# Adaptive-norm transformer layer on eight cores: projections laid one product a step, softmax guard per 512 queries, half of the values made in the first stage

## Chip, cores and metric

The kernel runs on the eight NeuronCores of one Trainium2 chip. Every core takes one of eight batch elements (2048 tokens of 1024 features) and runs the same program; the cores exchange nothing. The metric is device time in microseconds of the slowest core. The engines are named as in the profile: PE is TensorE, with PEld its weight loads, DVE is VectorE, ACT is ScalarE, POOL is GpSimd, and SP is SyncE, which here issues DMAs. A "q" behind a name (SPq) is the engine's sequencer.

## What is computed

For each batch element, with layer norms over the features:

```python
mod = (silu(c) @ wmod).reshape(6, D)             # sa, ca, ga, sb, cb, gb
ga, gb = sign(ga) * max(|ga|, .25), sign(gb) * max(|gb|, .25)
h = layernorm(x) * (1 + ca) + sa
y = layernorm(h) * ln_gamma + ln_beta
q, k, v = y @ Wq, y @ Wk, y @ Wv                 # 16 heads of 64
x = x + ga * (softmax(q k^T / 8) v @ Wo)
h = layernorm(x) * (1 + cb) + sb
a = 127 / max(|h|)                               # per token
x = x + gb * (round(h * a) / a @ W_ternary + bias)
```

W_ternary is unpacked from two-bit codes. Sizes: 2048 tokens, 1024 features.

## The kernel before

The program is written engine by engine, each with its own instruction list. Every engine works through its list in order, and semaphores tie the lists together.

**First stage** (to about 182 us). SP loads `wmod` for `sa` and `ca`, then `x`. Sixteen tiles of 128 tokens pass two layer norms on DVE, ACT and POOL, in iterations `it` of two tiles, and are transposed by DMA into `x2T`. When 512 tokens (a block b) are there, PE projects the keys and the queries of pair 0 for them, then the values of the first four pairs (four tiles of 128 tokens, eight products each, banks 2 to 5); ACT copies the values into `vt0` at `it` 6, 8, 10 and 12.

**Attention.** A pair is two heads; eight pairs, each with 64 steps: step s has pair p = s // 64 and r = s % 64. A step is 128 keys of both key halves against 512 queries. In PE's loop step s waits for `s_exp` (s+1), issues the score matmuls of step s+2 (`qk`, L774, L775, two banks that alternate), the two value matmuls (`pv`, L784) and a "filler". ACT's part of a step is one exponential of 128x1024 scores, whose bias `negB` is the guard: minus an upper bound on the scores, from the largest norms of queries and keys of the pair. Banks 4 and 5 hold the output of a head and 512 queries; DVE copies it out in `head_out` every 8 steps (two copies), and after every second one halves of a reciprocal (`recip`, at r = 2, 3; 19, 20; 46, 47; 57, 58) and the product (`normalise`) follow.

**Fillers.** Meanwhile PE projects the next pair. Two blocks of 512 tokens at a time go to banks 6 and 7, two products a step over eight steps (`QUP`, `pair_of_units`), for queries and keys in 32 steps. At r = 36 to 43 come eight matmuls of ones with the squares of q and k (`sq`, made by DVE) which give norms; DVE takes their maxima (`nmax`, L609), makes `gpr` at r = 44, ACT takes its root (Ln, then Exp) after the exponential of r = 46 and DVE writes `negB` at r = 49. In pairs 0 to 3 two more blocks of steps (`VUP`, r = 46 to 62, two products a step) make the values of the second four pairs, into `vt1`. SP copies each pair's q and k to the other partition half (`swap`, `swap_k`).

**Modulation and weights.** In pairs 4, 6 and 7 SP loads rows of `wmod` (`mod_load`, two buffers `wst2`) and DVE adds them up (`mod_sum`, at r = 1, 5, 9 and so on). PE sums them over partitions (L845) at r = 46, and DVE makes the gate `row` from that at r = 48 (`gate`, five passes over 1024 columns). In pair 5 DVE unpacks ternary weights and SP transposes them by DMA. In pair 7 the rows of Wo (`wos`) are loaded and multiplied by the gate into `wop`. SP issues the first two loads of pairs 6 and 7 directly behind the key swap of the pair before, at about r = 37.

**Last stage** (from about 820 us): output projection, second norm, quantisation, ternary matmul and stores, tile by tile. The change doesn't touch it.

## Time and profile before

| | us |
|---|---|
| median of 3 runs (lowest to highest) | 995.8 (995.38 to 995.93) |
| time of the profiled execution | 998.39 |
| its span, slowest core (core 3) | 996.9 |
| spans of the other cores | 984.9 to 993.7 |
| exponentials, first start to last start | 182.0 to 816.0 |
| PE, DVE, ACT busy, share of the span | 79%, 66%, 66% |
| granted PE clock, mean of core 3 | 0.925 |

The profile shows one execution on its slowest core, in microseconds from the start of the span. Matmul ends are modelled and reach over the start of the next, so the distance between starts is what counts. The same holds in a smaller way for DVE and ACT, whose next instruction starts about 0.1 us before the shown end of the last.

### The profile page before, as it was taken

Reading aid. Unit: us, or ns where it says so; the run is one execution under the profiler, and the core shown is the slowest. Engines: PE = TensorE matmul, PEld = TensorE weight load, DVE = VectorE, ACT = ScalarE, POOL = GpSimd, SP = SyncE. Lnnn points to the kernel's source line nnn. Section 1 sums busy time; section 2 is a strip of 40 time slices with the busy share of each in tenths; the row PEclk is TensorE's granted clock in tenths of the full one; section 3 lists DMA queues with packets and bytes.
Section 4 is the critical chain, followed back from the end, with each engine's and each line's share of the span. In section 5 each row is a group of like instructions: output and inputs, shape, how many; then the busy total and the mean of one; then the engine's idle time right before and its main releaser. Section 6 shows DMA issues by size and latency. Waiting matters only on the chain.

```text
span 996.9 us, 11865 instructions; the slowest of 8 cores (984.9 to 996.9 us)
## 1 busy us (share of the span) xinstructions
PE 791.3 (79%) x3432; PEld 255.3 (26%) x3432; DVE 660.6 (66%) x923; ACT 653.5 (66%) x707; POOL 149.7 (15%) x75
## 2 busy tenths in 40 slices
PE   0200458899999999999969979989999995888765
PEld 0100123232332332232222222223222222333322
DVE  3698883137546545554746766675698788899994
ACT  0034452688889888988867858899899973232321
POOL 1154440100000000000000000000000004554543
PEclk9955778999999999999998979999999997899997
DMA  8966621602002002001144202412235631345334
GB/s 220 301 98 140 106 43 27 90 22 33 1 22 32 1 22 33 1 11 29 16 130 124 33 0 43 73 45 85 67 114 157 190 141 53 96 107 151 113 95 148
DMA packets 78973, 79.94 MB, mean 80 GB/s; under 512 B 62144, under 2 KB 64192, under 8 KB 77888
## 3 DMA queue, kind: packets, MB, share of 16 engines
q1 hardware_dynamic: 60096, 72.89, 26.5%
q0 software_dynamic: 18816, 6.30, 6.1%
q8 instruction: 30, 0.49, 0.2%
q14 instruction: 31, 0.25, 0.1%
HBM read 60.31 MB, written 8.39 MB: 69 GB/s over the span
## 4 chain that ended last, share of the span: by engine, by line
PE 54%; DVE 24%; issue 8%; ACT 6%; DMA 5%; DVEq 2%; ACTq 0%; SPq 0%; POOLq 0%; POOL 0%
PE PS L784 21%; PE PS L774 13%; PE PS L793 13%; DVE hr L700 4%; DMA wst<-wmod 4%; ACT pr L398 3%; DVE nmax L609 2%; PE PS L904 2%; DVE hr L697 2%; DVE amx L703 2%; DVE mm L490 2%; PE PS L753 1%; DVE bst L455 1%; ACT jka L370 1%; DVE sq L616 1%
## 5 line engine op out<-in xcount | busy, mean ns | idle before, releaser
L398 ACT ACTIVATE pr<-PS,negB 128x1024 bf16<-128x1024 f32 x512 | 551.6, 1132 | 81.2 <-PE PS L775 79.5
L784 PE MATMUL PS<-pr,vt 128*128 128x512 bf16 x1024 | 312.2, 387 | 0.5 <-ACT pr L398 0.4
L793 PE MATMUL PS<-x2T,wqk 128*128 128x512 bf16 x448 | 135.3, 384 | 9.3 <-DVE q_st L603 7.8
L546 DVE COPY ot<-PS 64x512 f32<-64x512 f32 x64 | 43.9, 687 | 111.4 <-PE PS L784 111.1
L553 DVE RECIPROCAL rt<-rt 128x256 f32<-128x256 f32 x64 | 107.8, 1722 | 0.5
L904 PE MATMUL PS<-wtf,qT 128*128 128x512 bf16 x256 | 73.7, 453 | 43.0 <-DVE x L725 30.0
L774 PE MATMUL PS<-q_st,k_st 64*128 64x512 bf16 x256 | 99.0, 387 | 8.7 <-ACT pr L398 3.7
L774 PE MATMUL PS<-q_sw,k_sw 64*128 64x512 bf16 x256 | 98.9, 386 | 4.0
L775 PE MATMUL PS<-q_sw,k_sw 64*128 64x512 bf16 x256 | 99.9, 391 | 0.0
L775 PE MATMUL PS<-q_st,k_st 64*128 64x512 bf16 x256 | 99.6, 389 | 0.0
L784 PEld LDWEIGHTS PS<-pr,vt 128*128 128x128 bf16 x1024 | 61.8, 97 | 117.7 <-issue 108.8
L746 PE MATMUL PS<-x2T,wqk 128*128 128x512 bf16 x64 | 21.4, 508 | 81.0 <-DVE x2T L507 81.0
L332 POOL TENSOR_TENSOR x<-x,gbias 128x1024 f32<-128x1024 f32 x16 | 39.4, 2461 | 273.2 <-DVE hr L697 273.2
L417 ACT ACTIVATE zr<-hr,magc,asc 128x1024 f32<-128x1024 f32 x16 | 19.8, 1240 | 88.2 <-DVE asc L711 88.2
L300 POOL DMA_DIRECT2D wqk<-wq x8 | 7.1, 892 | 403.3 <-PE PS L793 369.3
L793 PEld LDWEIGHTS PS<-x2T,wqk 128*128 128x128 bf16 x448 | 41.2, 98 | 64.0 <-issue 21.8
L888 PE MATMUL PS<-wop,attn 128*128 128x512 bf16 x256 | 57.4, 379 | 0.0
L774 PEld LDWEIGHTS PS<-q_st,k_st 64*128 64x128 bf16 x256 | 23.6, 93 | 120.0 <-issue 120.0
L337 POOL TENSOR_SCALAR q<-zr 128x1024 bf16<-128x1024 f32 x16 | 44.3, 2768 | 67.0 <-ACT zr L417 67.0
L774 PEld LDWEIGHTS PS<-q_sw,k_sw 64*128 64x128 bf16 x256 | 23.7, 93 | 114.8 <-issue 114.8
L904 PEld LDWEIGHTS PS<-wtf,qT 128*128 128x128 bf16 x256 | 27.9, 113 | 88.6 <-issue 71.1
L700 DVE SCALAR_TENSOR_TENSOR hr<-hr,r,sbr 128x1024 f32<-128x1024 f32 x16 | 49.0, 3060 | 1.7
(126 smaller groups left out, 862.3 us busy)
## 6 DMA issues: line engine op xcount, KB each, us to landing
wst<-wmod SPq DMA_DIRECT2D x32, 512.0 KB, 4.6
wst<-wmod SPq DMA_DIRECT2D x8, 1024.0 KB, 8.5
xt<-x SPq DMA_DIRECT2D x16, 512.0 KB, 8.2
xr<-x SPq DMA_DIRECT2D x16, 512.0 KB, 4.1
out<-x SPq DMA_DIRECT2D x16, 512.0 KB, 3.2
q_sw<-q_st SPq DMA_DIRECT2D x16, 256.0 KB, 3.6
wos<-wo SPq DMA_DIRECT2D x8, 512.0 KB, 6.7
wqk<-wq POOLq DMA_DIRECT2D x8, 256.0 KB, 5.7
```

Of the source, the lines that this page charges most:

```text
L332: g.tensor_tensor(x1[:, k % 7, :], x1[:, k % 7, :], gbias[:, :], ALU.add).then_inc(s_xg, 1)
L337: g.tensor_scalar(q8[:, k % 2, :], zr[:, k % 2, :], MAGIC, None, ALU.subtract).then_inc(s_q, 1)
L398: a.activation(pr[:, s % 4, :], bank2(2 * (s % 2)), AF.Exp, bias=negB[:, p % 2:p % 2 + 1], scale=0.125).then_inc(s_exp, 1)
L546: v.tensor_copy(ot[val, o, :], PS[val, 4 + b % 2, :])
L553: v.reciprocal(rt[:, n % 2, c], rt[:, n % 2, c])
L700: v.scalar_tensor_tensor(hr[:, i % 3, :], hr[:, i % 3, :], r2[:, c], sbr[:, :], ALU.mult, ALU.add)
L774: t.matmul(PS[:, b, :], ke, qe, start=True, stop=True)
L775: t.matmul(PS[:, b + 1, :], ko, qo, start=True, stop=True, tile_position=(64, 0)).then_inc(s_qk, 1)
L784: ins = t.matmul(PS[:, 4 + (s // 8) % 2, :], vt[:, j + 8 * h, p % 4, m], pr[:, s % 4, c], start=(j == 0 and h == 0), stop=(j == 7 and h == 1))
L793: ins = t.matmul(PS[:, 6 + u, :], lhs(k, u), rhs(k, u), start=(k == 0), stop=(k == 7))
L888: ins = t.matmul(PS[:, 2 * (k % 2) + c, :], attn[:, d, k * 128:(k + 1) * 128], wop[:, d, c * 512:(c + 1) * 512], start=(d == 0), stop=(d = ...
L904: ins = t.matmul(PS[:, 4 + 2 * (i % 2) + c, :], qT[:, i % 4, f, :], wtf[:, f, c * 512:(c + 1) * 512], start=(f == 0), stop=(f == FC - 1))
```

## The change

Three things change together.

- **Projections.** The work of the next pair is cut into units of one block of 512 tokens, one product a step over eight steps, in bank 6 or 7 in turn. Unit u = s // 8 fills the whole attention: in pair p units k = 0 and 1 make query blocks 2 and 3 of pair p itself, k = 2 to 5 key blocks 0 to 3 of pair p+1, k = 6 and 7 its query blocks 0 and 1. DVE copies unit u out at steps 8(u+1), squares it at +1; PE makes its norm at +2, DVE takes the maximum at +3.
- **Guard.** There is one `negB` column for each block of 512 queries: DVE makes the product for it at +3 of each query unit, ACT takes the root after the exponential of +4, and DVE writes `negB` at +5. Before it was once a pair.
- **Values.** A second value buffer `wv2` holds the other half of Wv; 12 of the 16 value units of the second four pairs are made in the first stage, four more behind the first two score products, which DVE copies out. The first stage makes queries of pair 0 for two blocks only. The two fills of `vt0` and `vt1` with ones on POOL come earlier.

The swaps become smaller and follow each unit. The loads of `mod_load` and `wos` stand behind the swap of the unit before them; the gate `row` is made in halves at r = 37 and 45, and the products into `wop` move to r = 18 to 46.

```diff
-    QUP = ((0, 0, 0), (9, 0, 2), (18, 1, 0), (27, 1, 2))
-    VUP = ((46, 0), (55, 2))
...
+    def unit(u):
+        p, k = u // 8, u % 8
+        if k < 2:
+            return 0, p, k + 2
+        if p == 7:
+            return None
+        return (1, p + 1, k - 2) if k < 6 else (0, p + 1, k - 6)
...
@@ SP
+                for k in range(8):
+                    if p in (4, 6):
+                        for kc in ((0, 1, 2, 3), (4, 5), (6, 7), (), (), (), (), ())[k]:
+                            mod_load(MODP[p], kc, kc + (8 if p == 6 else 0))
...
+                    if p == 7 and k < 2:
+                        for kc in ((0, 1, 2, 3), (4, 5))[k]:
+                            mod_load(4, kc, 16 + kc)
+                    if unit(8 * p + k) is not None:
+                        w, up, ub = unit(8 * p + k)
+                        sy.wait_ge(s_fe, 8 * p + k + 1)
+                        if w == 0:
+                            swap_q(up % 2, ub)
+                        else:
+                            swap_k(up % 2, ub)
+
+            for kc in range(8):
+                if kc >= 4:
+                    sy.wait_ge(s_wo, kc - 3)
+                sy.dma_start(wos[:, kc % 4, :], wo_h[kc * 128:(kc + 1) * 128, :]
+                             ).then_inc(d_wo[kc % 4], 16)
...
@@ ACT
-                    for i in range(4 * b, 4 * b + 4):
-                        a.wait_ge(s_vp, i + 1)
+                    if b == 0:
+                        a.wait_ge(s_one, 1)
+                    for n in range(8 * b, 8 * b + (8 if b < 3 else 4)):
+                        vt, i = (vt0, vt1)[n // 4 % 2], 4 * b + n % 4
+                        a.wait_ge(s_vp, n + 1)
...
-                if p < 7 and r == 46:
-                    a.wait_ge(s_g, p + 2)
...
+                if s >= 12 and (s - 12) % 8 == 0:
+                    u = (s - 12) // 8
+                    if unit(u) is not None and unit(u)[0] == 0:
+                        guard_root(4 * unit(u)[1] + unit(u)[2])
...
@@ DVE
+                u = s // 8 - 1
+                if u >= 0 and unit(u) is not None:
+                    w, up, ub = unit(u)
+                    st = (q_st, k_st)[w][:, up % 2, ub * 512:(ub + 1) * 512]
+                    if s % 8 == 0:
+                        v.wait_ge(s_fp, u + 1)
+                        v.tensor_copy(st, PS[:, 6 + u % 2, :]).then_inc(s_fe, 1)
+                    if s % 8 == 1:
+                        v.wait_ge(s_fe, u + 1)
+                        v.tensor_tensor(sq[:, u % 2, :], st, st, ALU.mult).then_inc(s_sqr, 1)
+                    if s % 8 == 3:
+                        n = nk[:, ub:ub + 1] if w else nq[:, ub % 2:ub % 2 + 1]
+                        v.wait_ge(s_np, norms_before(u) + 1)
+                        v.reduce_max(n, PS[:, 6 + u % 2, :], AX.X).then_inc(s_nm, 1)
+                        if w == 0:
+                            guard(up, ub)
+                        elif ub == 3:
+                            key_max(up)
+                    if s % 8 == 5 and w == 0:
+                        guard_end(up, ub)
...
+                if p in (4, 6) and r in (37, 45):
+                    h = (r - 37) // 8
...
-                    if r < 32 and r % 4 == 3:
-                        i = r // 4
+                    if 18 <= r < 50 and r % 4 == 2:
+                        i = (r - 18) // 4
...
@@ PE, first stage, then the fillers
+                if b < 3:
+                    for n in range(8 * b + 4, 8 * b + 8):
+                        if n == 4:
+                            t.wait_ge(d_v[1], 16)
+                        t.wait_ge(s_ve, n - 3)
+                        value_unit(n, 2 + n % 4)
...
+                    ins = t.matmul(PS[:, 6 + u % 2, :], wqk[:, up % 2, w, k, :],
+                                   x2T[:, k, ub * 512:(ub + 1) * 512], start=(k == 0), stop=(k == 7))
+                    if k == 7:
+                        ins.then_inc(s_fp, 1)
+                if k == 2 and u >= 1 and unit(u - 1) is not None:
+                    n = u - 1
+                    t.wait_ge(s_sqr, norms_before(n) + 1)
+                    t.matmul(PS[:, 6 + n % 2, :], onesb[:, :], sq[:, n % 2, :],
+                             start=True, stop=True).then_inc(s_np, 1)
...
             qk(0)
             qk(1)
+            t.wait_ge(s_nm, 6)
+            for n in range(28, 32):
+                value_unit(n, 4 + n % 4)
+            t.wait_ge(s_vl, 4)
```

DVE's list around the guard, before: the last maxima of a pair, the guard, and what comes next (r = 43 to 49).

```order
L609 TENSOR_REDUCE nmax<-PS 128x1 [waits s_np] x2
L528 TENSOR_REDUCE nq_108<-nmax 128x1 [waits s_nm]
L529 TENSOR_REDUCE nq_108<-nmax 128x1
L531 TENSOR_TENSOR gpr<-nq_108 128x1
L553 RECIPROCAL rt<-rt 128x256 [waits s_o]
L553 RECIPROCAL rt<-rt 128x256
L546 COPY ot<-PS 64x512 [waits s_at,s_pv]
L547 COPY rt<-PS 64x512
L558 TENSOR_TENSOR attn<-ot,rt 128x512
L535 TENSOR_SCALAR negB<-gsq 128x1 [waits s_gs]
```

DVE's list now, at r = 56 to 61 of a pair, the guard of query block 0 of the next pair.

```order
L569 COPY ot<-PS 64x512 [waits s_at,s_pv]
L570 COPY rt<-PS 64x512
L635 CAST q_st<-PS 128x512 [waits s_fp]
L576 RECIPROCAL rt<-rt 128x256 [waits s_o]
L638 TENSOR_TENSOR sq<-q_st 128x512 [waits s_fe]
L576 RECIPROCAL rt<-rt 128x256
L581 TENSOR_TENSOR attn<-ot,rt 128x512
L642 TENSOR_REDUCE nq<-PS 128x1 [waits s_np]
L552 TENSOR_TENSOR gpr<-nq,mk 128x1 [waits s_gs]
L558 TENSOR_SCALAR negB<-gsq 128x1 [waits s_gs]
```

The guard product (`gpr`) now stands behind an eviction, two half reciprocals and a `normalise` in the list; before, it stood in front of them.

SP's list between pair 5 and pair 7, before (the last transposes of pair 5, and the loads for pair 6 in the fourth row).

```order
L250 DMA_TRANSPOSE wtf<-tern 128x8x128 [waits s_tn] x4
L212 DMA k_sw<-k_st 64x1024 [waits s_fe]
L213 DMA k_sw<-k_st 64x1024
L218 DMA wst_51<-wmod 128x1024 [waits s_ma] x6
L207 DMA q_sw<-q_st 64x2048 [waits s_fe]
L208 DMA q_sw<-q_st 64x2048
L218 DMA wst_51<-wmod 128x1024 [waits s_ma] x2
L212 DMA k_sw<-k_st 64x1024 [waits s_fe]
```

SP's list now, from the last key swaps of pair 5 to the loads of pair 6 in the sixth row.

```order
L225 DMA k_sw<-k_st 64x512 [waits s_fe] x3
L217 DMA q_sw<-q_st 64x512 [waits s_fe]
L218 DMA q_sw<-q_st 64x512
L217 DMA q_sw<-q_st 64x512 [waits s_fe]
L218 DMA q_sw<-q_st 64x512
L230 DMA wst_51<-wmod 128x1024 [waits s_ma] x4
L217 DMA q_sw<-q_st 64x512 [waits s_fe]
L218 DMA q_sw<-q_st 64x512
L230 DMA wst_51<-wmod 128x1024 [waits s_ma] x2
L217 DMA q_sw<-q_st 64x512 [waits s_fe]
```

The first loads for pair 6 stood in front of every wait for a unit that runs in pair 6. They now stand behind the swap of the last unit of pair 5, which is copied out at r = 0 of pair 6.

ACT's list in the first stage around the value copies of `it` 6, before (`vt_49` is `vt0`).

```order
L373 ACTIVATE lv_104<-va_103,epsc 128x2 [waits s_v2]
L376 ACTIVATE r_105<-lv_104 128x2
L382 ACTIVATE vt_49<-PS 128x4x2x64 [waits s_vp] x4
L352 ACTIVATE lv_97<-mv_96,epsc 128x2 [waits s_v1]
L354 ACTIVATE r_98<-lv_97 128x2
L362 ACTIVATE yr<-xt,nm_106,r_105 128x1024 [waits s_n2,s_d_t1]
L362 ACTIVATE yr<-xt,nm_106,r_105 128x1024 [waits s_d_t2]
```

ACT's list there now (`vt_52` is `vt1`).

```order
L381 ACTIVATE lv_105<-va_104,epsc 128x2 [waits s_v2]
L384 ACTIVATE r_106<-lv_105 128x2
L393 ACTIVATE vt_49<-PS 128x4x2x64 [waits s_one,s_vp]
L393 ACTIVATE vt_49<-PS 128x4x2x64 [waits s_vp] x3
L393 ACTIVATE vt_52<-PS 128x4x2x64 [waits s_vp] x4
L360 ACTIVATE lv_98<-mv_97,epsc 128x2 [waits s_v1]
L362 ACTIVATE r_99<-lv_98 128x2
L370 ACTIVATE yr<-xt,nm_107,r_106 128x1024 [waits s_n2,s_d_t1]
```

Four more copies, whose matmuls PE makes only after copies of the first four, stand between the statistics of `it` 6 and those of `it` 7.

## Rows read from the trace of the kernel before

**Rows 1.** By tile `negB`: count, ns min/median/max, first and last start (us).
```profile
L398 ACT ACTIVATE pr<-PS,negB x512: 1107/1115/1315, 182.0 to 816.0; 128x1024 bf16<-128x1024 f32 x171
```

**Rows 2.** Timeline, PE, steps with two products: start us, us, what.
```profile
347.87 0.39 PE L774 MATMUL PS<-q_st,k_st 64*128 64x512 bf16 x1
...
349.16 0.39 PE L774 MATMUL PS<-q_st,k_st 64*128 64x512 bf16 x1
```

**Rows 3.** Timeline, PE, steps with one norm matmul.
```profile
390.05 0.38 PE L821 MATMUL PS<-sq,onesb 128*128 128x512 bf16 x1 [0.35 <-DVE sq L616]
...
391.12 0.38 PE L821 MATMUL PS<-sq,onesb 128*128 128x512 bf16 x1
```

**Rows 4.** Timeline, ACT, steps 45 to 50 of pair 2.
```profile
398.24 2.19 ACT L398 ACTIVATE pr<-PS,negB 128x1024 bf16<-128x1024 f32 x2 [0.80 <-PE PS L775]
400.33 0.28 ACT L402 ACTIVATE gln<-gpr,epsc 128x1 f32<-128x1 f32 x1
...
400.83 4.21 ACT L398 ACTIVATE pr<-PS,negB 128x1024 bf16<-128x1024 f32 x4
```

**Rows 5.** Timeline, DVE, evictions and guard of pair 2.
```profile
388.69 0.68 DVE L603 CAST k_st<-PS 128x512 bf16<-128x512 f32 x1
389.48 0.76 DVE L616 TENSOR_TENSOR sq<-q_st 128x512 bf16<-128x512 bf16 x2
390.53 0.69 DVE L609 TENSOR_REDUCE nmax<-PS 128x1 f32<-128x512 f32 x1 [0.29 <-PE PS L821]
...
395.39 0.69 DVE L547 COPY rt<-PS 64x512 f32<-64x512 f32 x1
...
398.94 0.69 DVE L609 TENSOR_REDUCE nmax<-PS 128x1 f32<-128x512 f32 x1 [0.28 <-PE PS L821]
...
400.03 0.16 DVE L531 TENSOR_TENSOR gpr<-nq 128x1 f32<-128x1 f32 x1
400.14 3.36 DVE L553 RECIPROCAL rt<-rt 128x256 f32<-128x256 f32 x2
```

**Rows 6.** Timeline, all engines, first steps of pair 4.
```profile
502.93 0.35 SPq L229 DMA_DIRECT2D gbias<-fbias  x1
...
515.76 0.75 DVE L564 TENSOR_SCALAR macc<-wst,sc 128x1024 f32<-128x1024 f32 x1 [10.96 <-DMA wst<-wmod]
...
520.47 1.28 DVE macc L568
```

**Rows 7.** Timeline, SP: a query swap, then the next load.
```profile
698.62 0.47 SPq L207 DMA_DIRECT2D q_sw<-q_st  x1
...
699.81 5.57 SPq L218 DMA_DIRECT2D wst<-wmod  x2
```

**Rows 8.** DMA issues of the page: count, KB each, us to landing.
```profile
wst<-wmod SPq DMA_DIRECT2D x32, 512.0 KB, 4.6
...
wos<-wo SPq DMA_DIRECT2D x8, 512.0 KB, 6.7
```

**Rows 9.** Timeline, ACT, first stage: value copies, then the next statistics.
```profile
123.55 2.04 ACT L382 ACTIVATE vt<-PS 128x512 bf16<-128x512 f32 x4
129.63 0.29 ACT L352 ACTIVATE lv<-mv,epsc 128x2 f32<-128x2 f32 x1 [4.04 <-DVE mv L458]
```

**Rows 10.** Timeline, PE: first stage, gate row, column sums, last stage.
```profile
149.67 5.57 PE L746 MATMUL PS<-x2T,wqk 128*128 128x512 bf16 x16 [8.96 <-DVE x2T L507]
...
571.20 1.88 PE L845 MATMUL PS<-macc,onesf 128*128 128x512 f32 x4
...
582.38 3.54 PE PS L851 x16
...
904.64 4.61 PE L904 MATMUL PS<-wtf,qT 128*128 128x512 bf16 x13 [2.83 <-DVE x L725]
```

**Rows 11.** Stretches: us, PE, PEld, DVE, ACT, POOL busy (x), PEclk, DMA, GB/s.
```profile
519.00:529.00 10.00, 5.90 (x16) 1.31 (x16) 7.64 (x9) 2.23 (x2) 0.00 (x0) 0.50 0.42 129
...
904.60:908.00 3.40, 3.36 (x8) 1.19 (x9) 3.29 (x4) 1.15 (x2) 3.40 (x2) 0.50 0.00 0
```

More of the change, by code:

```diff
@@ L144, in build_nc @@
     d_qk = [sem(f"d_qk{i}") for i in range(2)]
-    d_v = sem("d_v")
-    d_sw = [sem(f"d_sw{i}") for i in range(2)]
+    d_v = [sem(f"d_v{i}") for i in range(2)]
+    d_swk = [sem(f"d_swk{i}") for i in range(2)]
+    d_swq = [sem(f"d_swq{i}") for i in range(4)]
     d_m = [sem(f"d_m{i}") for i in range(2)]
@@ L220, in mod_load @@
                              ).then_inc(d_m[n % 2], 16)
-            swap(0, (s_kqe, 8))
-            swap_k(0, (s_kqe, 8))
+            for b in range(4):
+                sy.wait_ge(s_kqe, (1, 3, 5, 6)[b])
+                swap_k(0, b)
+                if b < 2:
+                    sy.wait_ge(s_kqe, (2, 4)[b])
+                    swap_q(0, b)
             for p in range(NP):
-                n = (p + 1) % 2
-                u0 = units_before(p)
                 if p == 4:
@@ new lines, in _ @@
+            for kc in range(8):
[3 more added lines that the diff above has]
+                             ).then_inc(d_wo[kc % 4], 16)
+                if kc in (3, 4):
+                    mod_load(4, kc + 3, 19 + kc)
+            for kc in range(4):
+                mod_load(3, kc, 24 + kc)
+            for i in range(4):
+                sy.wait_ge(s_wo, 5 + i)
+                sy.dma_start(xr[:, i, :], x_h[i * 128:(i + 1) * 128, :]).then_inc(d_xr[i], 16)
@@ L271, in _ @@
+            for kc in range(4, 8):
+                mod_load(3, kc, 24 + kc)
             for k in range(NT + 4):
@@ L656, in _ @@
                                     ALU.subtract, ALU.mult).then_inc(s_tn, 1)
-                if p == 6 and r == 48:
-                    v.wait_ge(s_mp, 3)
-                    gate(row[:, :], cb1[:, :], sbr[:, :], bank2(6)).then_inc(s_me, 1)
                 if p == 7:
@@ L737, in _, with value_unit @@
             t.wait_ge(d_qk[0], 32)
-            t.wait_ge(d_v, 16)
+            def value_unit(n, bank):
+                i, wvh = 4 * (n // 8) + n % 4, (wv, wv2)[n // 4 % 2]
+                for k in range(FC):
+                    ins = t.matmul(PS[:, bank, :], x2T[:, k, i * 128:(i + 1) * 128], wvh[:, k, :],
+                                   start=(k == 0), stop=(k == FC - 1))
+                ins.then_inc(s_vp, 1)
             for b in range(4):
@@ L741, in _ @@
                 c = slice(b * 512, (b + 1) * 512)
[L742 removed]
+                for j in range(2 if b < 2 else 1):
                     if b > 0 and j == 0:
[L744 removed]
+                        t.wait_ge(s_kqe, (0, 2, 4, 5)[b])
                     for k in range(FC):
@@ L837, in filler @@
+                if p == 4 and r == 52:
+                    t.wait_ge(s_nm, norms_before(u - 1) + 1)
+                    for c in range(FC):
+                        ins = t.matmul(PS[:, 7, c:c + 1], macc[:, c * 128:(c + 1) * 128],
+                                       onesf[:, 0:1], start=True, stop=True)
+                    ins.then_inc(s_mp, 1)
                 if p == 7 and r in (31, 63):
                     t.wait_ge(s_ma, 24 if r == 31 else 32)
-                    if r == 31:
-                        t.wait_ge(s_me, 3)
-                    else:
-                        t.wait_ge(s_me, 4)
```

352 lines of the change are left out of this document (138 added, 214 removed).

## Prediction

> **What bounds the kernel now.** I read the granted clocks and spans of the cores first, then the exponentials by tile, which give the attention its bounds: 512 of them start between 182.0 and 816.0 us, 634.0 of a span of 996.9 [rows 1]. Then the timeline of each engine inside a pair. With two products, PE's score matmuls start 1.29 apart [rows 2]; with one norm matmul a step, 1.07 to 1.08 [rows 3]; so one 512-column matmul is 0.215, and a step without any would be 0.86. ACT alone runs an exponential per 1.0 (four in 4.21, of which the last has 1.11) [rows 4]. So PE sets the pace wherever a step carries a filler, and ACT sets it by a little where none does. Before, 288 steps carry two products and 224 none or a norm. The remaining stalls of the attention sit in pair 4, where DVE waits for a load until 515.76 [rows 6] and later makes the gate while PE waits 5.62 [rows 10]. The reader is to see that DVE is never the busiest engine, but that PE and ACT both wait for single results of it; so what stands in front of those results in DVE's list decides.
>
> **Base of the new attention.** There are 58 units of eight steps: eight steps of 1.08 and one norm of 0.215 make 8.84 a unit [rows 2, 3], 512.7 in all. The last 48 steps run at ACT's pace, taken as 1.02 [rows 4], 49.0. Sum 561.7, against 634.0. The 128 value products that left are most of the 72 between them. This sum holds only if no step waits for DVE. The next parts price the waits.
>
> **The guard.** Let A be the start of PE's score matmul in the first step after a unit. DVE starts 0.48 after the matmul that it waits for (390.05 to 390.53) [rows 3, 5], so `head_out` starts at about A. Its two copies at 0.69 end at A+1.4; cast, then squares 0.79 after the cast's start (388.69 to 389.48), A+2.15; PE could start the norm 0.57 later (389.48 to 390.05) [rows 3, 5], at A+2.7. Its own place is the end of the third step, A+3.1. Maximum at A+3.6; `gpr` stands 1.09 behind the start of a maximum with two small passes between (398.94 to 400.03), so 0.8 without them; Ln 0.3 after `gpr`, the next exponential 0.5 after Ln (400.33 to 400.83) [rows 4, 5], at A+5.2. PE needs that exponential to end, A+6.2, for its score matmul at five steps and a norm, A+5.6. It loses 0.6. That is the least a query unit costs. Half reciprocals (3.36 for two) [rows 5] in front of `gpr` add to it:
> - block 2, r = 8: none in front, 0.6; eight times, 4.8.
> - block 3, r = 16: the reciprocal of r = 19 in front. Maximum at A+4.3 instead of 3.6, loss 1.3; eight times, 10.4.
> - block 0, r = 56: one reciprocal stands even before the squares, so the norm comes at A+4.3 and PE loses 1.2 at once; then the second reciprocal and `normalise` (0.7), maximum at A+6.5, exponential at A+8.1, PE at A+9.1. Loss 3.5; seven times, 24.5.
> - block 1, r = 0 of the next pair: both reciprocals, maximum at A+5.9, exponential at A+7.5, loss 2.9; seven times, 20.3.
> - keys block 3, r = 48: `normalise` before the cast, 0.3; seven times, 2.1.
>
> Sum 62.1. What ACT spends on the roots, 0.5 each (the exponential at 400.83 is that much late), is inside: it alone would fit in PE's slack of 0.6, since an exponential ends that long before PE asks for it.
>
> **The loads.** DVE's `mod_sum` at r = 1 stands before the guard of r = 3, and ACT waits for that guard behind the exponential of r = 4. In pair 4 the loads follow a query swap now: cast done at A+2.0, swap and next issue 1.2 later (698.62 to 699.81) [rows 7], so the bias load at A+3.2. From that issue to the first sum took 12.83 (502.93 to 515.76) [rows 6], so A+16.0; pass 0.7, reciprocals 3.4, maximum to exponential 1.6: A+21.7, and PE at A+22.7, a loss of 17.0, of which 2.9 is counted: 14.1. In pairs 6 and 7 the first load lands 4.6 after A+3.2 [rows 8]: exponential at A+13.5, loss 8.9, 6.0 more than counted, twice. In pair 7 `wos` is issued behind the swap of block 3 and lands at A+3.2+6.7 [rows 8]; the first `wop` pass (1.2) and a reciprocal stand before that guard, so its exponential comes at A+14.4 instead of about 3.6 without a guard, 10.8 or 9.6 more than counted. Sum 35.7. After such a wait PE runs at half clock for a while: from 519 to 529 it was granted 0.50 with 5.90 busy [rows 11], so some 2.5 lost with two products, 2.2 with one, four times: 8.8.
>
> **Smaller items.** Passes over 1024 columns (1.28) [rows 6] stand before guards: a `mod_sum` at r = 9 and 17 in pairs 4 and 6 and at r = 9 in pair 7, 3.0; ternary passes in pair 5, 3.3. Gates: the column sums cost PE 1.88 per 1024 columns [rows 10]; the half gates take DVE five passes of about 0.64, 3.2. The first is hidden by three steps up to 0.2; the second stands before two reciprocals and the eviction at r = 48, and makes the squares late by 3.2. So 5.4 in pairs 4 and 6 each, plus 1.8 for the eight small sums (3.54 at half clock [rows 10]) and 2.0 for the sums of pair 7: 14.6. Short waits can also bring the half clock: behind an idle time of 2.83 PE restarts at 904.64, and 904.60 to 908.00 is granted 0.50 [rows 10, 11], up to 1.7 lost. The two long guard waits, 14 in all, are of that size. I take seven at 1.5, 10.
>
> **First stage.** At `it` 6 ACT copies the first four values from 123.55 and was next needed at 129.63 [rows 9]. Now unit 4 starts behind the first copy, at 124.2. Four units are 32 x 0.215 = 6.9, and a start after idle time adds about 1.8 (the 16 products from 149.67 took 5.57, not 3.6) [rows 10]: 132.9. ACT is free at 134.0, 4.4 late, and 3.1 of that reach DVE's chain. At `it` 8 the next four units run from 149.9 to 158.5, and block 2 starts then instead of at 149.67. From there: keys 1.7, values 6.9, norm 0.2, values 6.9, keys 1.7, values 6.9, norm and copy 1.0, first scores 0.6, last values 6.9, DVE's last copy 1.1. PE's loop starts at 192.4. In step with it the first exponential would be at 190.8 (two steps less 0.5), against 182.0 [rows 1]: 8.9 later. If the copies hid, it would be about 2, if PE stays at half clock, 12. Last stage: unchanged, with loads and gate ready in both.
>
> **Sum.** 561.7 + 62.1 + 35.7 + 8.8 + 3.0 + 3.3 + 14.6 + 10 = 699.2, against 634.0: +65.2. With 8.9 the span goes from 996.9 to 1071.0. The profiled execution's own time is 998.39, 2.6 above the median of the runs, so +74.1 on 995.8 gives **1070**.
>
> The Trainium skill, in "TensorE: Matmul & The Clock Gate", section "HAM oscillation — how this bites in real kernels", describes bursts of matmuls between waits where each burst begins at the low clock again, and by it every one of the 14 waits would bring the half clock. With 1.5 each the sum would be 1081, the first rival. The trace of before shows it behind one such wait [rows 10, 11].
>
> **The rivals.**
> - *Half clock after every guard wait*: 21 instead of 10, **1081**. For it: the stretch from 904.60. Against: attention is denser on both sides of the wait than that stage. Chance 0.2, inside my range.
> - *The guard waits mostly hide*: if DVE reached the maxima without reciprocals in front, each query unit would cost 0.6 (30 of them, 18, instead of 62) and no short wait would slow the clock: 44 and 10 less, **1016**. Against: the reciprocals wait for `head_out` alone, which is done, so DVE enters them at once. Chance 0.12.
> - *Faster*: ACT is never held. It decides in the guard of block 1: `gpr` must be there 3.5 earlier than I count it, and the first loads must have landed by r = 1. Then the waits, loads and clock terms (62.1 + 35.7 + 8.8 + 10) are nil, 582.6 + 8.9 against 634.0, **953**. Against: the load is issued only behind the cast of r = 0, and needs 4.6. Chance 0.04.
> - *The order is not what the text says* (DVE taking later instructions first): excluded by the row at 515.76, where everything behind the blocked sum waited. It would give the time of the case above.
>
> **How the numbers follow.** The forecast with its own spread (0.64) and the first rival (0.2) give 1038 to 1095: below, the first stage hidden (7), no short clock loss (10) and guard waits at three quarters (15); above, every clock loss (11), first loads as slow as `wos` (4), the first stage at half clock (3) and some for what I left out. The hidden waits lie below that. Faster by over 0.2% 0.04, within 0.2% 0.01, slower by over 0.2% 0.95; 0.2% is about what a measurement of this kernel can tell from no change.
>
> **What would show it.** Right: one-product steps at 1.08 in PE's timeline; ACT waiting for `gpr` behind the exponential of r = 4 in each pair, over 14 us in pair 4 and some 8 in pairs 6 and 7; DVE blocked on `wst` at r = 1 of these and on `wos` at r = 18 of pair 7; PE's loop starting near 192. The attention as a whole should take near 700. Wrong: pairs 1 to 3 far below 79 us each (70.7 and the five losses of a pair, 8.6), which would mean that the guard waits are hidden; or steps above 1.1 without any wait, which would mean that the base is mis-sized.

## The result, and the profile after

| | before | changed |
|---|---|---|
| time, median, us | 995.8 | 1088.2 |
| ratio, 95% interval | | 1.0916 [1.0895, 1.0937] |
| profiled execution: own time, span | 998.4, 996.9 | 1085.8, 1084.0 |
| first and last exponential start | 182.0, 816.0 | 187.9, 906.0 |
| ACT idle ahead of the root, 32 roots | | 103.2 |

The change makes the kernel 9.2% slower. The forecast was 1070, with 1038 to 1095 around it; the span is 87.1 longer, where 74 was forecast. The times given are medians of all executions of a kernel, while ratios and differences between kernels leave out executions in which one die ran at a lower granted clock (one of the five here, 1154.5 us, without which the median is 1087.0).

By tile `negB`, as in [rows 1] (count, ns min/median/max, first and last start), and the group of all roots (busy, mean ns, idle time before them and what ended it):

```profile
L412 ACT ACTIVATE pr<-PS,negB x512: 1105/1114/1299, 187.9 to 906.0; 128x1024 bf16<-128x1024 f32 x171
```

```profile
L399 ACT ACTIVATE gln<-gpr,epsc 128x1 f32<-128x1 f32 x32 | 9.4, 295 | 103.2 <-DVE gpr L552 103.2
```

ACT stood idle for 103.2 us ahead of its 32 roots, and every one of these waits ended with DVE's `gpr`. Without a wait a step does what the base assumed: the score matmuls of PE's timeline with one product a step stand 1.07 apart, against 1.29 in [rows 2].

```profile
197.49 0.39 PE L804 MATMUL PS<-q_st,k_st 64*128 64x512 bf16 x1
...
198.56 0.39 PE L804 MATMUL PS<-q_st,k_st 64*128 64x512 bf16 x1
```

A guard of query block 0, r = 56 to 60 of pair 0: DVE's timeline, then ACT's.

```profile
260.42 1.74 DVE L576 RECIPROCAL rt<-rt 128x256 f32<-128x256 f32 x1
262.08 0.36 DVE L638 TENSOR_TENSOR sq<-q_st 128x512 bf16<-128x512 bf16 x1
262.36 1.74 DVE L576 RECIPROCAL rt<-rt 128x256 f32<-128x256 f32 x1
264.17 0.69 DVE L581 TENSOR_TENSOR attn<-ot,rt 128x512 bf16<-128x512 f32 x1
264.78 0.68 DVE L642 TENSOR_REDUCE nq<-PS 128x1 f32<-128x512 f32 x1
265.62 0.16 DVE L552 TENSOR_TENSOR gpr<-nq,mk 128x1 f32<-128x1 f32 x1 [0.16 <-issue]
```

```profile
265.88 0.29 ACT L399 ACTIVATE gln<-gpr,epsc 128x1 f32<-128x1 f32 x1 [3.63 <-DVE gpr L552]
...
266.38 4.35 ACT L412 ACTIVATE pr<-PS,negB 128x1024 bf16<-128x1024 f32 x4
271.56 1.11 ACT L412 ACTIVATE pr<-PS,negB 128x1024 bf16<-128x1024 f32 x1 [0.82 <-PE PS L805]
```

DVE is never idle here. It works through one reciprocal ahead of the squares and through another with the normalising product ahead of the maximum, while ACT stands for 3.63. The 0.82 at 271.56 is the second part of the price: PE has started again at half clock. The stretches behind this wait and behind that of r = 4 (us, then busy time and count of PE, PEld, DVE, ACT, POOL, then PEclk, DMA share, GB/s), with pair 4 as a whole:

```profile
268.70:272.10 3.40, 3.33 (x10) 0.80 (x10) 0.00 (x0) 2.54 (x3) 0.00 (x0) 0.50 0.01 2
282.30:285.70 3.40, 3.40 (x10) 0.67 (x8) 0.12 (x1) 2.64 (x3) 0.00 (x0) 0.50 0.00 0
...
517.90:632.20 114.30, 88.06 (x349) 26.14 (x348) 59.74 (x85) 70.97 (x73) 1.75 (x2) 0.81 0.25 63
```

The loads of pair 4, in the timelines of SP, DVE and ACT:

```profile
523.84 0.52 SPq L243 DMA_DIRECT2D gbias<-fbias  x1
...
525.37 2.25 SPq L230 DMA_DIRECT2D wst<-wmod  x2
```

```profile
535.48 0.75 DVE L587 TENSOR_SCALAR macc<-wst,sc 128x1024 f32<-128x1024 f32 x1 [12.36 <-DMA wst<-wmod]
...
540.47 0.29 ACT L399 ACTIVATE gln<-gpr,epsc 128x1 f32<-128x1 f32 x1 [15.71 <-DVE gpr L552]
```

From the bias load to the first sum took 11.6 (12.83 in [rows 6]), and ACT stood 15.71. `wos` in pair 7 came as a smaller item: DVE stood 4.54 for it and ACT 8.52.

```profile
857.32 1.23 DVE L686 TENSOR_TENSOR wop<-wos,row 128x1024 bf16<-128x1024 f32 x1 [4.54 <-DMA wos<-wo]
...
861.17 0.29 ACT L399 ACTIVATE gln<-gpr,epsc 128x1 f32<-128x1 f32 x1 [8.52 <-DVE gpr L552]
```

The second half gate of pair 4, r = 45 to 52, DVE and then PE:

```profile
600.87 3.36 DVE L576 RECIPROCAL rt<-rt 128x256 f32<-128x256 f32 x2
...
607.12 0.42 DVE L638 TENSOR_TENSOR sq<-k_st 128x512 bf16<-128x512 bf16 x1
```

```profile
607.69 0.59 PE L841 MATMUL PS<-sq,onesb 128*128 128x512 bf16 x1 [3.63 <-DVE sq L638]
...
611.93 3.41 PE L853 MATMUL PS<-onesf,macc 128*128 128x1 f32 x16
```

Gate, reciprocals and eviction stand in front of the squares, PE waits 3.63 for them, starts again at half clock, and so the small sums take 3.41.

**Where the time went.** I call excess what eight steps take, from exponential start to exponential start, beyond the base of 8.84 (8.16 in the last 48 steps). By place, of the slowest core:

| place | forecast | measured |
|---|---|---|
| r = 60 to 3, seven times | 24.5 | 33.0 |
| r = 4 to 11, pairs 0 to 3 | 8.7 | 13.6 |
| r = 4 to 11, pairs 4, 6, 7 (loads, half clock behind them) | 41.4 | 40.1 |
| r = 12 to 19, all pairs | 4.8 | 7.2 |
| r = 20 to 27, pairs 0 to 3 | 5.2 | 5.6 |
| r = 20 to 27, pairs 4 and 6 | 2.6 | 9.8 |
| r = 20 to 27, pair 7 (`wos`) | 13.1 | 9.8 |
| pair 5, r = 4 to 11 and 20 to 27 (ternary) | 7.5 | 10.0 |
| r = 28 to 59 (gates, key units) | 16.7 | 23.7 |
| sums in front of guards | 3.0 | in the rows above |
| half clock behind short waits | 10.0 | in the rows above |
| all | 137.5 | 152.8 |

So the attention has 15.3 more than forecast on a base that came out 1.1 shorter; the loop begins 1.8 later than forecast, and the last stage is 2.9 shorter. That makes the 13 between 1071.0 and 1084.0. The first exponential does start at 187.9, but PE makes the last values behind the first two score products, so the first four exponentials take 9.1 where the base has 4.4: in step with the loop the first would start at 192.6, against 190.8 in the forecast.

### The profile page after: what moved, and what is told of

Same layout as the page of the kernel before. It is cut to its first block, busy times and chain, and to the rows that moved or that the text cites. A ratio compares the mean times of both kernels' runs of the same rounds, so it can differ in the third digit from the quotient of the medians.

```text
span 1084.0 us, 12337 instructions; the slowest of 8 cores (1070.2 to 1084.0 us)
## 1 busy us (share of the span) xinstructions
PE 810.8 (75%) x3432; PEld 256.7 (24%) x3432; DVE 663.6 (61%) x961; ACT 665.9 (61%) x767; POOL 150.5 (14%) x75
## 4 chain that ended last, share of the span: by engine, by line
PE 46%; DVE 23%; issue 9%; ACT 7%; DVEq 7%; DMA 6%; SPq 1%; POOL 1%; ACTq 0%; POOLq 0%
PE PS L814 19%; PE PS L804 12%; PE PS L834 7%; PE PS L760 4%; DMA wst<-wmod 4%; DVE hr L718 4%; ACT pr L412 4%; DVEq L549 4%; DVE rt L576 3%; DVEq L580 2%; DVE rt L570 2%; DVE q_st L635 2%; DVE hr L715 1%; DVE amx L721 1%; ACT jka L378 1%
## 5 line engine op out<-in xcount | busy, mean ns | idle before, releaser
L412 ACT ACTIVATE pr<-PS,negB 128x1024 bf16<-128x1024 f32 x512 | 545.8, 1119 | 56.7 <-PE PS L805 54.9
L814 PE MATMUL PS<-pr,vt 128*128 128x512 bf16 x1024 | 326.2, 402 | 0.5 <-ACT pr L412 0.4
L834 PE MATMUL PS<-x2T,wqk 128*128 128x512 bf16 x464 | 185.2, 399 | 0.5
L804 PE MATMUL PS<-q_st,k_st 64*128 64x512 bf16 x256 | 102.5, 401 | 71.7 <-ACT pr L412 68.8
L804 PE MATMUL PS<-q_sw,k_sw 64*128 64x512 bf16 x256 | 103.7, 405 | 26.3 <-ACT pr L412 24.7
L805 PE MATMUL PS<-q_st,k_st 64*128 64x512 bf16 x256 | 104.2, 407 | 0.0
L805 PE MATMUL PS<-q_sw,k_sw 64*128 64x512 bf16 x256 | 103.2, 404 | 0.0
L924 PE MATMUL PS<-wtf,qT 128*128 128x512 bf16 x256 | 68.7, 430 | 45.0 <-DVE x L743 31.7
L760 PE MATMUL PS<-wv,x2T 128*128 128x512 bf16 x256 | 62.0, 404 | 18.4 <-ACT vt L393 18.4
L399 ACT ACTIVATE gln<-gpr,epsc 128x1 f32<-128x1 f32 x32 | 9.4, 295 | 103.2 <-DVE gpr L552 103.2
L834 PEld LDWEIGHTS PS<-x2T,wqk 128*128 128x128 bf16 x464 | 47.3, 102 | 68.9 <-issue 25.2
L771 PE MATMUL PS<-x2T,wqk 128*128 128x512 bf16 x48 | 12.9, 427 | 53.2 <-DVE x2T L522 53.2
```

The source lines that it names most:

```text
L412: a.activation(pr[:, s % 4, :], bank2(2 * (s % 2)), AF.Exp, bias=negB[:, 4 * (p % 2) + qb:4 * (p % 2) + qb + 1], scale=0.125).then_inc(s_e ...
L760: ins = t.matmul(PS[:, bank, :], x2T[:, k, i * 128:(i + 1) * 128], wvh[:, k, :], start=(k == 0), stop=(k == FC - 1))
L804: t.matmul(PS[:, b, :], ke, qe, start=True, stop=True)
L805: t.matmul(PS[:, b + 1, :], ko, qo, start=True, stop=True, tile_position=(64, 0)).then_inc(s_qk, 1)
L814: ins = t.matmul(PS[:, 4 + (s // 8) % 2, :], vt[:, j + 8 * h, p % 4, m], pr[:, s % 4, c], start=(j == 0 and h == 0), stop=(j == 7 and h == 1))
L834: ins = t.matmul(PS[:, 6 + u % 2, :], wqk[:, up % 2, w, k, :], x2T[:, k, ub * 512:(ub + 1) * 512], start=(k == 0), stop=(k == 7))
```

## The experiments

The theory: DVE takes its list in order, so whatever stands ahead of `gpr` (reciprocals, a blocked sum) holds ACT, ACT holds PE, and PE's idle time brings the half clock. Its rivals: the chain of norm, maximum and root is the wait whatever precedes it; the loads are hidden beside it; the root costs by itself; the low clock has another cause. Each kernel is the changed one with the edit shown, where nothing else is said.

### Reciprocals behind the guards

```diff
-                if r in (2, 3, 4) and p > 0:
+                if r in (5, 6, 7) and p > 0:
...
-                for qb, r0 in ((0, 19), (1, 46), (2, 57)):
+                for qb, r0 in ((0, 21), (1, 46), (2, 61)):
```

> The changed kernel with the half reciprocals and the normalising product of block 0 (r = 19 to 21), block 2 (r = 57 to 59) and block 3 (r = 2 to 4 of the next pair) moved behind the guard product: r = 21 to 23, 61 to 63 and 5 to 7. Theory of DVE's order: the waits behind the exponentials of r = 60 and r = 4 are long because reciprocals stand in front of gpr. They fall from 3.7 and 2.9 to the 0.9 that the wait behind r = 12 costs: 20 us at r = 60, 8 at r = 4 of pairs 1, 2, 3 and 5, 10 in pairs 4, 6 and 7 (3.4 of reciprocals behind each load), 4 at r = 20, so 42; and the half clock behind the short waits, some 12, goes with them: 1087 - 54 = 1033 us. Rival A (the waits go but the half clock stays): 1045. Rival B (the chain of norm, maximum and root is itself the wait, whatever stands in front): 1080 to 1087.

Measured: **1025.0**, ratio to before 1.0299 [1.0274, 1.0324]. DVE's timeline and ACT's at the same place:

```profile
259.99 0.69 DVE L642 TENSOR_REDUCE nq<-PS 128x1 f32<-128x512 f32 x1 [1.02 <-PE PS L841]
260.84 0.16 DVE L552 TENSOR_TENSOR gpr<-nq,mk 128x1 f32<-128x1 f32 x1 [0.16 <-issue]
260.95 1.75 DVE L576 RECIPROCAL rt<-rt 128x256 f32<-128x256 f32 x1
...
261.10 0.29 ACT L399 ACTIVATE gln<-gpr,epsc 128x1 f32<-128x1 f32 x1 [0.91 <-DVE gpr L552]
```

The same reciprocal stands behind `gpr` now, and ACT's wait is 0.91 instead of 3.63. The excess at r = 60 to 3 fell from 33.0 to 7.2, at r = 4 to 11 from 60.9 to 33.2, at r = 20 to 27 from 28.0 to 14.7. 62 went where 54 were expected; both rivals are out, for the half clock went with the waits.

### Loads out of the guards' way

```diff
+                    mod_load(MODP[4], 0, 0)
+                    mod_load(MODP[4], 1, 1)
                     sy.dma_start(gbias[:, :], fb_h.partition_broadcast(128)).then_inc(d_fb, 16)
...
+                    if p in (5, 6) and k == 6:
+                        for kc in (0, 1):
+                            mod_load(MODP[p + 1], kc, kc + 8 * (p - 4))
...
+                if p == 4 and 5 <= r < 36 and r % 4 == 1:
+                    mod_sum(r // 4 - 1, r // 4 - 1)
...
-                    if 18 <= r < 50 and r % 4 == 2:
+                    if r in (24, 26, 28, 30, 34, 38, 42, 46):
```

> The changed kernel with its loads taken out of the guards' way, and nothing else: the first two weight loads of pairs 6 and 7 are issued in the pair before, those of pair 4 ahead of the bias and packed loads, and the weighted sums of pair 4 run at r = 5, 9, ..., 33 instead of 1 to 29; the products into wop run at r = 24, 26, 28, 30, 34, 38, 42, 46 instead of 18 to 46. Theory (the guard at r = 3 and at r = 19 stands behind a blocked sum or product): the excess over the base between r = 4 and 11 falls from 18.5 to some 4.6 in pair 4, from 10.9 and 10.7 to some 5.9 in pairs 6 and 7 (4.6 and one sum of 1.3), and that between r = 20 and 27 of pair 7 from 9.8 to some 2.5: 31 in all, 1087 - 31 = 1056 us. Rival (the loads lie beside the reciprocals and the guard would be as late without them): under 10 us gained, 1077 to 1087.

Measured: **1061.3**, ratio 1.0659 [1.0630, 1.0688]; 26 gained, 31 expected. At r = 4 to 11 the excess is 2.6, 5.0 and 6.4 in pairs 4, 6 and 7 (it was 18.5, 10.9, 10.7), and at r = 20 to 27 of pair 7 5.2 instead of 9.8, where 2.5 were expected, and 1.9 of that came back in the eight steps behind. The loads were on the path, nearly in the size forecast.

### Roots two exponentials later

```diff
-                if s >= 12 and (s - 12) % 8 == 0:
-                    u = (s - 12) // 8
+                if s >= 14 and (s - 14) % 8 == 0:
+                    u = (s - 14) // 8
...
-                    if s % 8 == 5 and w == 0:
+                    if s % 8 == 7 and w == 0:
```

> The changed kernel with ACT's root of a guard two exponentials later (behind r mod 8 = 6 instead of 4) and the product that makes negB at r mod 8 = 7 instead of 5; DVE's order is otherwise as it was. Theory (what is lost is ACT standing at the root while gpr is late): every wait is shorter by two steps, 2.1 us. At r = 12 and 20 it vanishes (7 and 11 us), at r = 4 of pairs 1, 2, 3 and 5 it falls from 2.9 to 0.8 and its half clock goes (15), in pairs 4, 6 and 7 it falls by 2.1 each (6), at r = 60 from 3.7 to 1.6 and the half clock there goes too (15 and 8): 62, 1087 - 62 = 1025 us. Rival A (at r = 60 and r = 4 the norm matmul on PE, behind squares that wait for a reciprocal, is what costs): half of the gain at most there, 1050 to 1060. Rival B (the root itself, 0.5 of ACT and its table functions, is the cost wherever it stands): 1087.

Measured: **1023.5**, ratio 1.0286 [1.0259, 1.0313]. The excess at r = 60 to 3 is 10.2, at r = 12 to 19 0.6, at r = 20 to 27 12.9. Both rivals are out: the 32 roots are as many and as long as before, and cost next to nothing where `gpr` is there. The same waits can be taken away from either side, by a `gpr` that is made earlier or by a root that asks for it later.

### Work for PE inside the waits

```diff
             for s in range(NS):
+                if (s % 64 == 61 and s < 448) or (s % 64 == 5 and s > 64):
+                    t.wait_ge(s_o, s // 8)
+                    for _ in range(10):
+                        t.matmul(PS[:, 4 + (s // 8 + 1) % 2, :], onesb[:, :], x2T[:, 0, 0:512],
+                                 start=True, stop=True)
                 t.wait_ge(s_exp, s + 1)
```

> The changed kernel, with ten more matmuls of 512 columns on PE ahead of its wait at r = 61 (pairs 0 to 6) and at r = 5 (pairs 1 to 7), on constants and into the idle bank of the head outputs, where they are overwritten: work that nobody needs, 2.15 us at full clock in gaps of 2.5 and 2.9. Nothing else is altered, so every wait keeps its length. Theory (the low clock behind a short wait is brought on by PE's idle time in it): the excess at r = 60 falls from 5.1 to 3.7 in the pairs that had the low clock, 33 to 26 in all, that at r = 4 of pairs 1, 2, 3 and 5 by 1.6 each, 6 in all: 1087 - 13 = 1074 us. In pairs 4, 6 and 7 the waits of 8 and more still bring it. Rival A (the low clock has another cause, such as ACT and DVE together, or comes by the time of the run): 1087. Rival B (the added matmuls run at half clock and end after the exponential): 1087 to 1100.

Measured: **1075.3**, ratio 1.0789 [1.0760, 1.0818]. PE's timeline at r = 61 of pair 0 (core 3), and by tile `gpr`, on the slowest core, what its waiters lost (us, times):

```profile
263.13 2.32 PE L887 MATMUL PS<-x2T,onesb 128*128 128x512 bf16 x10
265.83 0.37 PE L804 MATMUL PS<-q_sw,k_sw 64*128 64x512 bf16 x1 [0.37 <-ACT pr L412]
```

```profile
DVE gpr L552: 105.4, 32
```

ACT waits as long as ever (105.4 against 103.2), PE does 140 useless matmuls, and the kernel is 13 us faster. The excess at r = 60 to 3 is 3.7 in each pair, where it was 3.7 to 6.4; at r = 4 to 11 of pairs 1, 2 and 3 it is 3.0 to 3.3 (4.5 to 4.8). So the half clock behind the short waits of r = 60 and r = 4 is worth 12.7 (6.8 and 5.9), and what brings it is PE's idle time. In pair 5 the ten matmuls did not fill the wait of r = 4: 2.2 of 4.4 stayed idle, the low clock came on all eight cores, and 7.2 of excess fell to 5.9 only.

### Reciprocals out of the gate's way

```diff
-                for qb, r0 in ((0, 19), (1, 46), (2, 57)):
+                for qb, r0 in ((0, 19), (1, 51 if p in (4, 6) else 46), (2, 57)):
```

> The changed kernel with only the half reciprocals and the normalising product of block 1 in pairs 4 and 6 at r = 51 to 53 instead of 46 to 48, so that they no longer stand between the second half gate of `row` and the squares of r = 49. Theory (PE's norm at r = 50 waits for squares that stand behind gate and reciprocals): the excess at r = 52 to 59, 6.3 in pair 6 and 11.1 in pair 4, goes in pair 6 and falls to some 4 in pair 4, where the reciprocals now stand in front of the small gate: 1087 - 13 = 1074 us. Rival (the gate itself, with PE's column sums, is the cost): at most the 3.5 of the reciprocals less in each, 1080.

Measured: **1075.3**, ratio 1.0779 [1.0746, 1.0811]. The excess at r = 52 to 59 fell from 11.1 to 1.7 in pair 4 and from 6.3 to 0.0 in pair 6; 3.8 came back at r = 60 to 3. It is the reciprocals between gate and squares that cost, and not the gate. Without the wait of PE the small sums run at full clock too (1.84 instead of 3.41).

### One part alone, in the kernel before

```diff
-                    if r == 44:
+                    if r == 47:
                         guard(p + 1)
```

> The kernel before, with its guard product moved from r = 44 to r = 47 in DVE's list, behind the two half reciprocals of r = 46 and 47; nothing else. Theory (a guard that stands behind reciprocals makes ACT, and with it PE, wait for about what the reciprocals take): gpr comes some 3.4 later, ACT stands at the root behind the exponential of r = 46, and seven pairs lose some 3.1 each, 22 in all, plus the half clock behind such a wait, 1.5 in half of them: 996 + 27 = 1023 us. Rival A (every one of the seven waits brings the half clock, at 1.29 a step before worth 2.5 each): 1035. Rival B (in this kernel ACT has idle time beside two products a step, which takes the wait up): 996 to 1002.

Measured: **1025.1**, ratio 1.0301 [1.0269, 1.0333]: 29.6 slower. DVE and ACT at r = 45 to 47 of pair 0, and the stretch behind (columns as above):

```profile
236.18 3.35 DVE L553 RECIPROCAL rt<-rt 128x256 f32<-128x256 f32 x2
...
239.68 0.16 DVE L531 TENSOR_TENSOR gpr<-nq 128x1 f32<-128x1 f32 x1
```

```profile
239.93 0.29 ACT L402 ACTIVATE gln<-gpr,epsc 128x1 f32<-128x1 f32 x1 [2.88 <-DVE gpr L531]
```

```profile
241.00:247.80 6.80, 6.10 (x17) 1.50 (x18) 2.13 (x4) 4.30 (x5) 0.00 (x0) 0.50 0.00 0
```

One moved guard in a kernel that otherwise stays as it was shows both parts of the price, and that this kernel has no idle time of ACT that would take the wait up. Steps 44 to 51 take 15.9 instead of 10.2 in each of pairs 0 to 3: 5.7, of which some 3.1 is PE's idle time and the rest the half clock with two products a step.

### The edits together

The first three edits above (reciprocals, loads, roots; this kernel is called all_three), and:

```diff
-                for qb, r0 in ((0, 21), (1, 46), (2, 61)):
+                for qb, r0 in ((0, 21), (1, 33), (2, 61)):
...
-                if p in (4, 6) and r < 32 and r % 4 == 1:
+                if p in (4, 6) and 5 <= r < 36 and r % 4 == 1:
...
-                if p == 5 and r < 32 and r % 4 == 2:
+                if p == 5 and 5 <= r < 36 and r % 4 == 1:
```

> The changed kernel with the three edits together (reciprocals behind the guards, loads out of their way, roots two exponentials later), and three more of the same kind: the reciprocals of block 1 at r = 33 to 35, in front of the half gates instead of behind the second; the weighted sums of pair 6 and the ternary passes of pair 5 from r = 5 on. If the theory holds, nothing waits for DVE between the first and the last exponential, except for the column sums of the gates and the small gate of pair 4: 561.7 of the base and some 8 more, against 718 measured for the changed kernel (of which 4.7 are its start): 1087 - 144 = 943 us, which would be 5 per cent faster than the kernel before. If the base of one product a step hides a cost that shows only without the waits (the steps then run above 1.08), 960 to 980. If half of the excess has another cause than DVE's order, loads and roots, above 1010.

Measured: **985.2**, ratio 0.9904 [0.9877, 0.9932]: faster than before, but 42 above the expectation. Of the excess 46 are left, where 8 were expected; the rest of the 42 is a later loop start (1.4) and a longer last stage (4). Two of my new places were bad: the reciprocals of block 1 at r = 33 make the norm of r = 34 late (1.0 in each of pairs 0 to 3, 5.3 and 4.0 in pairs 4 and 6, where it was 1.0), and the ternary passes of pair 5, every fourth step, wait until the transpose of the tile before has landed:

```profile
590.86 8.83 SPq L259 DMA_TRANSPOSE wtf<-tern  x2
...
596.86 0.69 DVE L678 TENSOR_SCALAR enc<-pk 128x1024 int32<-128x1024 int32 x1 [3.33 <-DMA wtf<-tern]
```

```profile
L259 SPq DMA_TRANSPOSE wtf<-tern x8: 1232/1233/1439, 579.1 to 619.9; - x8
...
DMA to landing us min/median/max: 3.0/3.1/5.9
```

The row of 8.83 merges two transposes: each holds SP's queue for 1.23 only, and the second is issued at 598.46, behind DVE's next `tern`. What DVE waits for is the landing, about 6 after the issue at 590.86.

### The bad places mended

Of this edit (the kernel is called second_set) the main part is shown; SP's transposes follow the ternary passes, one a unit, and loads and bias product moved as the expectation says.

```diff
-                for qb, r0 in ((0, 21), (1, 33), (2, 61)):
+                for qb, r0 in (((0, 21), (1, 51), (2, 61)) if p in (4, 6) else
+                               ((0, 21), (1, 43), (2, 51))):
...
-                if p == 5 and 5 <= r < 36 and r % 4 == 1:
-                    i = r // 4 - 1
+                if p == 5 and r % 8 == 5:
+                    i = r // 8
```

> The kernel called all_three with the places mended at which its trace still shows DVE ahead of a result that PE or ACT waits for: the reciprocals of block 1 at r = 43 to 45 (51 to 53 in pairs 4 and 6) instead of 33 to 35, where they make the norm of r = 34 late; those of block 2 at r = 51 to 53 (61 to 63 in pairs 4 and 6), ahead of the guard whose end they made late at r = 63; the ternary passes of pair 5 every eighth step instead of every fourth; the bias product of pair 4 at r = 35 of pair 5; and the last weight loads of pair 7 interleaved with wos. Theory: all_three still loses 5.3 at r = 60 to 63, 6.0 at r = 20 to 27, 8.7 at r = 28 to 35 and 14.6 at r = 36 to 43 over its base; of these 34.6 some 27 go: 985 - 27 = 958 us. If the waits only move to the new places: 975 to 985. If one of the new places is worse than the old one, above 985.

Measured: **962.8**, ratio 0.9672 [0.9645, 0.9698]. 22 of the 27 expected came; the excess at r = 28 to 51 fell from 25.7 to 8.7, at r = 20 to 27 from 6.0 to 1.3.

### First stage: copies earlier

```diff
+                    if it in (6, 8):
+                        value_copies(range(4 * it - 24, 4 * it - 20))
                     a.wait_ge(s_v2, g + 1)
```

> The changed kernel with only ACT's order in the first stage altered: the copies of the first four value units of `it` 6 and of `it` 8 stand behind the squares and in front of the wait for the variance, instead of behind the statistics that follow it. Theory: PE stood idle for 12.1 from 111.4 and for 6.3 from 143.9 only because the second four units wait for banks that ACT empties late; with the first copies 3.6 and some 1.5 earlier, the loop starts 5 earlier: 1087 - 5 = 1082 us. Rival (DVE's statistics set the start of the loop, not PE's value units): no change, 1087. Rival (the copies make the squares or the variance late, which they precede): 1088 to 1092.

Measured: **1080.7**, ratio 1.0851 [1.0823, 1.0879]: 6.3 faster, since PE's second batches start 3.3 and 4.4 us earlier. Both rivals are out. The same edit on top of second_set (second_set_copies):

> The kernel called second_set with the early value copies of the kernel called copies_early. Theory: the two do not touch, so the 5 us of the first stage come on top: 958 - 5 = 953 us, 4.3 per cent faster than the kernel before. If the copies gain nothing, 958.

Measured: **957.6**, ratio 0.9610 [0.9580, 0.9639]; 5.7 on top of the other set, where 5 was expected. PE's value units were the chain here, as these rows of the changed kernel have it:

```profile
123.51 9.62 PE L760 MATMUL PS<-wv,x2T 128*128 128x512 bf16 x32 [12.09 <-ACT vt L393]
...
150.23 9.91 PE L760 MATMUL PS<-wv,x2T 128*128 128x512 bf16 x32 [6.30 <-ACT vt L393]
```

### What was left in pair 4

The three loads named in the expectation stood near the head of pair 4 and now stand behind its fourth swap, which is the second of keys (third_set; the first load is shown):

```diff
+                    if p == 4 and k == 4:
+                        sy.dma_start(gbias[:, :], fb_h.partition_broadcast(128)).then_inc(d_fb, 16)
```

> The kernel called second_set_copies with the bias load and the two packed loads of pair 4 behind the fourth key swap of that pair instead of between its first two and its next weight loads. Theory: the 6.6 that remain at r = 12 to 19 of pair 4 are a sum of DVE's that waits for a load standing behind these three; they fall to about 1: 957.5 - 5.5 = 952 us. Rival (the loads of pair 4 need that long in any order): 957.

Measured: **955.6**, ratio 0.9591 [0.9568, 0.9613]. The reason was wrong: the excess at r = 12 to 19 of pair 4 is still 6.0 on the slowest core (1.1 to 3.5 on the others). Its rows name another: the first load itself, issued at 474.99 (the row merges four loads, of which two are issued at once).

```profile
474.99 13.46 SPq L230 DMA_DIRECT2D wst<-wmod  x4
```

```profile
481.06 0.75 DVE L603 TENSOR_SCALAR macc<-wst,sc 128x1024 f32<-128x1024 f32 x1 [3.07 <-DMA wst<-wmod]
...
487.00 0.59 PE L858 MATMUL PS<-sq,onesb 128*128 128x512 bf16 x1 [3.13 <-DVE sq L655]
```

From there, with the first sum moved (fourth_set):

```diff
-                if p in (4, 6) and 5 <= r < 36 and r % 4 == 1:
-                    mod_sum(r // 4 - 1, r // 4 - 1 + (8 if p == 6 else 0))
+                if p in (4, 6) and (r == 7 or 9 <= r < 36 and r % 4 == 1):
+                    i = 0 if r == 7 else r // 4 - 1
+                    mod_sum(i, i + (8 if p == 6 else 0))
```

> The kernel called third_set with the first weighted sum of pairs 4 and 6 at r = 7, behind both half reciprocals, the normalising product and the end of the guard, instead of at r = 5 between the two reciprocals; the other sums stay. Theory: the 6.0 that third_set still loses at r = 12 to 19 of pair 4 come from DVE standing 3.07 at r = 5 for the first load, which lands 6 us after it is issued behind the query swap, with the reciprocal, the eviction and the squares of r = 9 behind it, so that PE waits 3.1 for those squares and starts again at half clock. At r = 7 the load is there: the 6.0 fall to about 1, 955.5 - 5 = 950.5 us. Rival (what stands behind the sum at r = 7 is late again, the eviction of r = 8): 953 to 956.

Measured: **953.0**, ratio 0.9576 [0.9561, 0.9592]. That excess is 0.1 now. The time gained 2 of the 5 expected, and the intervals of the two kernels overlap, so it is the excess that shows the edit at work: the slowest core alone had lost the 6.0 (956.8, the others 946.6 to 950.9); it is 949.7 now. By tile `gpr`, and a stretch of 73 us in pairs 2 and 3:

```profile
DVE gpr L568: 1.6, 2
```

```profile
352.00:425.00 73.00, 71.98 (x333) 21.13 (x338) 44.33 (x64) 71.15 (x74) 1.76 (x2) 1.00 0.17 23
```

ACT's 103.2 of waiting have become 1.6, and PE and ACT are both busy for over 97% at full clock. This version is 4.2% faster than the kernel before, with the projections laid as the change lays them: what the change lost was where it put the rest.

## Why the prediction was right or wrong

- **Base, 561.7.** Right: excess 0.0 at r = 28 to 35 in pairs 0 to 6. The aside that the 128 value products are most of the 72 saved is not: at 0.215 each they are 27.5, and the stalls of pair 4, which took 97.8 before against 75.5 for pair 5, are some 22 more. Nothing in the sum rests on it.
- **Guard waits, 62.1.** Right in mechanism, order and size. Without the low clock, r = 60 costs 3.7 (forecast 3.5), r = 4 3.0 to 3.3 (2.9), r = 12 0.9 (0.6), r = 20 1.4 (1.3).
- **Loads.** Right: 40.1 with the half clock behind them, 41.4 forecast. `wos` was priced too high, 13.1 against 9.8: it was there 5.1 after its issue, and I had taken 6.7.
- **Gates, 14.6 of the 16.7.** Too low, by 7.0 for the row. The wait for the squares was 4.2 and not 3.2, and the step "the second makes the squares late" ended there: I did not add the half clock behind a PE idle time of 3.6, though I had added it behind the loads. It took 2 in pair 6, and some 5 more than the 1.8 of my small sums in pair 4.
- **Half clock behind short waits, 10.** This is the term that was mis-sized. "I take seven at 1.5": at r = 60 and r = 4 of pairs 1, 2, 3 and 5 alone it is 12.7, shown by the run with work inside the waits; and I counted only the 14 long guard waits, while the guards of r = 20 in pairs 4 and 6, a sum of 1.28 later, had it too (9.8 against 2.6, of which 2.6 are the sums counted in another row). Together with the gates it makes up nearly all of the 15.3.
- **The first rival, 1081,** went the right way. The Trainium skill, in "TensorE: Matmul & The Clock Gate", section "HAM oscillation — how this bites in real kernels", has each burst behind a wait begin at the low clock, in a kernel that waits about 3 to 5 us for each DMA. The prediction carried that over to all 14 guard waits, seven of which came out as PE idle times of 2.5 only. The trace agrees for idle times of 2.9 (32 of 32 on the eight cores) and only in part for those of 2.5 (39 of 64).
- **First stage, +8.9.** 10.7 in fact: the batch from 150.23 took 9.91, not 8.6. The clock was granted at 0.50 until 156.0, so the start cost 3.0 over 32 x 0.215, where the forecast had 1.7. That PE's batches set the start of the loop is shown by the early copies; the size of the 1.8 is read from these rows alone.
- **Hidden waits (1016) and no wait (953)** did not come, for the reason given: DVE enters the reciprocals at once. By chance 953 is what a mended order reaches.
- **Last stage, 0.** It took 2.9 less, at a granted clock of 0.87 and then 0.91 where it was 0.83 and 0.89 before. I did not test why.

## What to carry to other kernels

If a small result is asked for more often (here four guards a pair instead of one), look at what stands ahead of it in its engine's list at each new place, and move that behind it, or ask for the result later; both gave over 60 us here. A load that an in-order engine waits for charges all that stands behind it, so place its consumer by the landing and not by the issue. And where PE stands for some 2.5 us or more, reckon with the half clock behind it: in the attention of the changed kernel it followed 39 of 64 such waits of 2.5 and all 88 of 2.9 and more, and behind the short ones it cost 1.4 to 2.7 us with one product a step; with two, behind an idle time of 3.1, it cost 2.6.
